# One step's transposes side by side, its query product split nine to three, and the key and value products in one place

**Profile.** The page is one execution under the profiler, slowest core; times in us unless marked ns, Lnnn a source line. Parts: engine busy times, 40 slices in busy tenths (PEclk is TensorE's granted clock), DMA queues, the critical chain, the costliest instruction groups (busy, mean ns, idle before and its releaser), DMA issues. The chain is left out here.

```text
span 858.7 us, 15560 instructions
## 1 busy us (share of the span) xinstructions
PE 828.0 (96%) x5032; PEld 683.5 (80%) x5032; DVE 654.8 (76%) x1284; ACT 521.3 (61%) x1376; POOL 561.1 (65%) x563
## 2 busy tenths in 40 slices
PE   6899999999999999999999999999999998899998
PEld 5888888888888888888888888888887874356666
DVE  7777777778777877787778777867777889888874
ACT  4656575657565656565656565656566544777672
POOL 4748676768585858586767676767677662655551
PEclk9999999999999999999999999999999999999999
DMA  9320011001100110011001100110001000000001
GB/s 285 108 87 26 26 37 37 26 25 38 39 26 25 38 38 26 26 37 38 25 25 39 37 26 25 40 36 25 27 25 38 14 0 1 1 1 14 25 15 48
DMA packets 26928, 31.69 MB, mean 37 GB/s; under 512 B 2640, under 2 KB 15440, under 8 KB 26848
## 3 DMA queue, kind: packets, MB, share of 16 engines
q1 hardware_dynamic: 26848, 30.69, 11.8%
HBM read 28.59 MB, written 2.10 MB: 36 GB/s over the span
## 5 line engine op out<-in xcount | busy, mean ns | idle before, releaser
L1896 POOL TENSOR_TENSOR qr<-qs,cst 128x512 f32<-128x512 f32 x64 | 83.1, 1299 | 144.3 <-ACT qs L1111 144.3
L1111 ACT ACTIVATE qs<-bank 128x512 f32<-128x512 f32 x64 | 38.3, 599 | 119.1 <-PE bank L604 119.1
L602 PE MATMUL bank<-wq_hi,hT_hi 128*128 128x512 f32 x256 | 109.7, 429 | 0.0
L1119 ACT ACTIVATE eq<-qs,qmx 128x128 f32<-128x128 f32 x256 | 99.8, 399 | 14.1 <-DVE qmx L1510 14.1
L671 PE MATMUL bank<-wo_hi,oF 128*128 128x512 f32 x256 | 104.0, 406 | 0.0
L604 PE MATMUL bank<-wq_hi,hT_lo 128*128 128x512 f32 x256 | 100.8, 394 | 0.0
L672 PE MATMUL bank<-wo_lo,oF 128*128 128x512 f32 x256 | 100.6, 393 | 0.0
L603 PE MATMUL bank<-wq_lo,hT_hi 128*128 128x512 f32 x256 | 99.9, 390 | 0.0
L1510 DVE TENSOR_REDUCE qmx<-qs 128x4 f32<-128x512 f32 x64 | 43.8, 684 | 72.6 <-ACT qs L1111 72.5
L1889 POOL TENSOR_TENSOR qswap<-qs,cst 128x256 f32<-128x256 f32 x128 | 91.7, 738 | 0.0
L563 PE MATMUL bank<-wkv_hi,hT_hi 128*128 128x256 f32 x256 | 86.7, 338 | 2.1 <-DVE hT_lo L1460 1.1
(11 more groups left out here) (232 smaller groups left out, 2325.0 us busy)
## 6 DMA issues: line engine op xcount, KB each, us to landing
raw<-in_Wq SPq DMA_DIRECT2D x32, 256.0 KB, 2.8
raw<-in_Wo SPq DMA_DIRECT2D x32, 256.0 KB, 2.7
xs<-in_x SPq DMA_DIRECT2D x8, 256.0 KB, 5.9
raw<-in_Wk SPq DMA_DIRECT2D x16, 128.0 KB, 2.4
raw<-in_Wv SPq DMA_DIRECT2D x16, 128.0 KB, 2.7
ctx_sb<-in_ctxT SPq DMA_DIRECT2D x4, 512.0 KB, 8.3
out_x<-fin SPq DMA_DIRECT2D x7, 256.0 KB, 2.0
raw<-in_AT SPq DMA_DIRECT2D x4, 256.0 KB, 2.6
```

The costliest lines, as they stand in the source:

```text
L602: pe.matmul(Qp[:, :], hi[c], wq_hi[k % 2][:, c, :], start=(c == 0), stop=False)
L1119: op = act.activation(eq[:, g, :], qs[:, g, :], ACT.Exp, bias=qmx[:, g:g + 1], accum_out=qsm[:, g:g + 1])
L1896: pool.tensor_tensor(qr[:, :, :], qs[:, :, :], table(K_COS, GRP), ALU.mult).then_inc(qrope_a, 1)
```

**Timings so far.**

| what | before |
|---|---|
| median of 3 runs | 863.3 us (862.58 to 863.52) |
| the profiled execution's own time | 860.61 us |
| span of its profile | 858.7 us |
| granted TensorE clock, mean | 0.996 |
| TensorE matmul (PE) busy | 828.0 us, 96% |
| TensorE weight load (PEld) busy | 683.5 us, 80% |
| VectorE (DVE) busy | 654.8 us, 76% |
| GpSimd (POOL) busy | 561.1 us, 65% |
| ScalarE (ACT) busy | 521.3 us, 61% |
| copy of the query, L1111, waits for L604 | 119.1 us in 48 waits |
| rotation, L1896, waits for the copy L1111 | 144.3 us in 63 waits |
| decays, L591, wait for ACT dec L1104 | 6.3 us in 21 waits |

**Computes.**

```python
x = x + attn(layernorm(x))      # the part that the change acts on
x = x + xattn(layernorm(x), ctx)
x = x + ffn(layernorm(x))

# attn: 32 query heads, 8 key/value heads (groups of 4), width 128, window 64
q, k, v = h @ Wq, h @ Wk, h @ Wv
g = log_sigmoid(k) / 16                       # decay of the linear part
S_t = S_{t-1} * exp(g_t)[:, None] + softmax(k)_t[:, None] * v_t
o_lin = softmax(q)_t @ S_t
y = softmax(rope(q) @ rope(k).T / sqrt(128), windowed) @ v
return bf16(0.5 * y + 0.5 * o_lin) @ Wo
```

**Patch.** On TensorE the query product of a step is cut after 9 of its 12 matmuls instead of after 6; the remaining 3 come behind the transposes of the probabilities, which so follow the transposes of the query directly. In the steps with key and value products the second sequence's 12 matmuls follow the first's, ahead of the output product, and no longer stand between the mix and the decayed scores. On ScalarE the copy of the query comes behind the copy of the rotated query's transposes, and on VectorE the query's maxima behind the decayed query and the join.

```diff
--- before.py
+++ after.py
@@ -596,7 +596,7 @@
             if n and part == 0:
                 pe.wait_ge(q_ok, n)
             hi, lo = of_token(b)
-            for c in (2 * part, 2 * part + 1):
+            for c in range(C - 1) if part == 0 else (C - 1,):
                 if b == 0:
                     pe.wait_ge(*split(NUMBER["q", k, c]))
                 pe.matmul(Qp[:, :], hi[c], wq_hi[k % 2][:, c, :], start=(c == 0), stop=False)
@@ -771,15 +771,16 @@
             if steps(n, 1):
                 transpose_q(n - 1)
                 transpose_qe(n - 1)
-            if steps(n, 0):
-                project_q(n, 1)
             if steps(n, 2):
                 if n == 2:
                     pe.wait_ge(router_ok, 1)
                     pe.wait_ge(pads_ok, 2)
                 transpose_p(n - 2)
+            if steps(n, 0):
+                project_q(n, 1)
             if w in (1, 2) and m_kv is not None:
                 project_kv(m_kv, w - 1, 0)
+                project_kv(m_kv, w - 1, 1)
             if steps(n, 3):
                 if n == 3:
                     pe.wait_ge(kvx_ok, 2)
@@ -795,8 +796,6 @@
             if n == 1:
                 keys_values()
                 router_matrix()
-            if w in (1, 2) and m_kv is not None:
-                project_kv(m_kv, w - 1, 1)
             if w == 0 and m_dec is not None:
                 decays(m_dec, 3)
             if steps(n, 1):
@@ -1214,8 +1213,6 @@
             if m_kv is not None and m_kv < 2:
                 m_kv = None
             units = units_at(n) if n < N else []
-            if steps(n, 0):
-                copy_q(n)
             if w == 0 and m_dec is not None:
                 exp_dec(m_dec, 1)
             if w == 3 and m_turn is not None:
@@ -1223,6 +1220,7 @@
             if steps(n, 1):
                 copy_qrT(n - 1)
             if steps(n, 0):
+                copy_q(n)
                 exp_q(n)
             if n == N - 1:
                 rsqrt2(0)
@@ -1670,12 +1668,12 @@
         for n in range(1, N):
             w = n % HALF
             units = units_at(n) if n < N else []
-            if steps(n, 0):
-                max_q(n)
             if steps(n, 1):
                 decay_q(n - 1)
             if steps(n, 2):
                 join(n - 2)
+            if steps(n, 0):
+                max_q(n)
             if steps(n, 3):
                 residual(n - 3)
             if steps(n, 0):
```

**Predicted.** TensorE was taken as the limit in the 64-step loop, its records without gaps, so only borders or waits could change the time: 863.3 - 0.3 + about 1 for some misses, 864.0 us, 8 times in 10 between 861.5 and 867.3.

**After the run.** Change in run time: +3.0%.

The changed kernel takes 888.32 us (median of 4 runs, 886.95 to 889.45) against 862.94 us (860.83 to 863.52, four runs) for the kernel before: ratio 1.0298, 95% interval 1.0275 to 1.0321. It is 25 us slower. In the profiled executions the span went from 858.7 to 886.7 us, 28.0 us.

A forecast was written before the change was run, and what follows sets the result against it.

The forecast's parts named there:

- the key and value half taken from behind the mix: TensorE, second key and value half: expected like the gathered transposes, 0.00 to 0.01 us a step, its weight load only moving.
- The borders: Between TensorE's products: gathering transposes trades 0.36 + 0.08 for 0.43 us, 0.00 to 0.01 us a step, under 0.6 in 64.
- The later query: Last query products come about 0.45 us later, and with them the copy, maxima, exponentials and GpSimd's chain.
- the decay products wait for their exponential: End of the mix: 0.3 us left normally, missed by about 0.3 us in six steps with a weight rounding, 1.8 us.
- slack for the transposes of the probabilities: TensorE, step at 426 us: 1.35 us of slack, minus 0.45 and 0.70, leaves 0.2 us.

**Why the prediction was wrong.**

**The measured outcome and its main cause.** 864.0 us was forecast, within 861.5 to 867.3, and 888.3 us came. The main cause is the second half of the key and value product that was moved from behind the scores to ahead of them. With that half put back alone the kernel took 868.0 us; with that half moved alone, and nothing else of the change, it took 893.2 us. Of the four steps of a quad (four sequences; w counts the steps), the stretch from the scores of w = 1 to those of w = 2 grew by 1.44 us (11.47 to 12.91 us) in 13 quads and by 0.6 us in the first, 19 us in all, as TensorE waits there for ScalarE to empty the one PSUM bank that all key and value products of the loop share.

**The step that failed.** The prediction said of this half: "For the key and value half taken from behind the mix I expect the same: its hidden or bare weight load moves to the decayed scores", and then asked of waits only for the transposes and the decays. The half was priced as a border between products, and its effect on the order was not followed. Its 1.43 us had stood between the scores and the next pair's product, on TensorE's side of a race: 8.05 us for the chain on VectorE and ScalarE from the scores over the softmax, the gate of the keys, its rounding and the copy that empties the bank, and 0.05 us from there to the product, against 8.08 us until TensorE was ready for it. The chain stayed at 8.04 us, TensorE's side shrank to 6.72 us. The rows that would have shown it stood in the trace of the kernel before, some 12 us behind those that the prediction names: the copy of values ended at 441.62, the product that needs its bank began at 441.67, and TensorE had been ready at 441.65. That its records stand without a gap was taken for slack; there was none.

**What showed the chain.** With the gate of the keys moved up VectorE's list, and the whole change in place, the kernel took 863.9 us: the copy ended 5.47 us after the scores in place of 8.04, and the waits at the bank were gone. That is still 0.25% above the kernel before (interval 0.10 to 0.41%), so the rest of the change gains nothing.

**The borders, small as forecast, but mis-sized.** The prediction held that a group of four transposes costs 0.44 us wherever it stands, and that gathering saves 0.00 to 0.01 us a step. After the change a group ahead of another takes 0.43 us and the last one 0.36 us, with 0.08 us more for the product behind it. With the gate moved up, four steps of a quad without other misses take 42.43 us against 42.57 us: 0.14 us, 0.03 to 0.04 us a step, or 2 us in 14 quads where under 0.6 us was forecast for the loop. Part of it is the first decay product of w = 0 that now comes 0.7 us later and takes 0.20 us (434.24 to 434.44) in place of 0.28 us (417.77 to 418.05).

**The later query, right, with a share left out.** The last query products now come about 0.45 us later, and with them all that hangs on them. The prediction saw the decay products wait for their exponential by 0.3 us wherever ScalarE rounds a weight ahead of it, six times, 1.8 us in all. With the half put back the stretch behind the scores of w = 0 is 10.72 us in six quads and 10.38 us in the others, 0.34 x 6 = 2.0 us. It saw 0.2 us of slack for the transposes of the probabilities; in the middle of the loop 0.18 us were left there, and 0.55 us in the quads where the decay products wait, and only in the last steps do they wait, 3.6 us in 4 waits against 1.5 us in 1. What it left out is that the later exponentials hold up VectorE's softmax, and through it the same bank: with the half put back that costs 0.13 us in seven quads and 0.53 us in six, 4.1 us. These 4.1 us and the 2.0 us of the decays, less 0.12 x 14 = 1.7 us at the borders, make 4.4 us of the 6.4 us by which that kernel is above the 861.6 us of the kernel before. (Of its idle shares of the other engines, VectorE's was 24% and not 25%; nothing hangs on it.)

**The rest of the difference.** Of the 28.0 us between the two profiled spans, 19 are the bank's waits. The key transposes of w = 3, 0.43 us longer in seven quads (9.84 against 9.41 us), and the wait for the decays, 0.33 us in six, add 5 us; the borders give back 0.14 x 14 = 2 us. 2.4 us came in the last eight steps, where the transposes wait for the probabilities, and 1.4 us behind the loop; these are not split further. 1.7 us came ahead of the loop (its first query product started at 46.22 us against 44.50 us). There the granted clock from 28.0 to 32.3 us was 0.50 against 0.99, the lower of its two levels (1.2 and 2.4 GHz), and the key and value matmuls started every 0.21 us in place of 0.12 us, behind waits for the normalised input. The one part of that code that the change touches is where the first query product is cut; with the same cut and only the gate moved up, the clock was 1.00 in that stretch. Why it differed is not shown.

**What to carry to other kernels.**

A saturated engine without idle time in its rows says nothing of slack: before a block of its work is moved across another, look up which wait of the work behind the block was met last, and by how much; here both sides met within 0.02 us, and of the 1.43 us taken from one of them nearly all came back as waiting, every four steps. Moving work ahead of an instruction delays all that hangs on that instruction by the length of the work, and in lists that run in order that includes everything that merely stands behind it. Where a buffer is shared, put the instruction that frees it, and what that one needs, as early in the lists as its data allow: one instruction moved was worth 24 us by the medians, 21 us of it in the 14 quads.

**What had not been expected of the hardware.**

Twelve key and value matmuls cost 1.43 us behind the mix (434.44 to 436.75 us before, 407.68 to 408.56 without them) and 1.44 us ahead of the output product (403.53 to 404.97), and three groups of transposes in a row cost 0.43, 0.43 and 0.36 us: moving float32 work across fp32r work changed little but the border. There a query product took 0.31 us in place of 0.23 us behind transposes, and a decay product 0.28 us in place of 0.20 us. The Trainium skill (Perfetto Trace Analysis, Optimization Strategy) says that consistent bubbles can mean that there isn't enough PSUM for the next tile; the trace agrees, with a bubble of 1.2 us in 13 quads and 1.7 us in the first at the one bank of the keys and values, but it was gone with the same one bank when the gate ran earlier. VectorE's gate took 0.83 to 1.12 us in the place where it runs beside GpSimd's and ScalarE's work and 0.68 us at its old one; the reason was not tried.
